# One-by-one row fetches by SyncE for half of the last group of a gather stage

## The diff under test

The first 8 tiles (1024 edges) of the last group are no longer gathered by GpSimd. SyncE loads their src indices into SBUF at the start of the stage, and in each of the groups 0 to 41 it reads 24 of them into registers, 8 at a time, and issues 24 DMAs of one row (512 bytes) each, from x to a buffer of its own, `early`; in group 42 it issues the 16 that are left. SyncE's loop over groups is unrolled. In the last group TensorE's order is another one: the product of the second half of group 47 comes after the first chunk, the loop product comes before the last two chunks, and the last half's product is made in two quarters of 4 tiles, each in a bank of its own. VectorE adds the loop product before the last full half.

```diff
+        early = sb("early", [P, TPP, D])
+        early_src = sb("early_src", [1, P * TPP], I32)
...
+        def early_rows(eng, r, n):
+            nodes = nc.values_load_multi_w_load_instructions(
+                early_src[0:1, r:r + n], engines=[eng.engine], min_val=0, max_val=N - 1,
+                skip_runtime_bounds_check_because="it is a node")[1]
+            for j in range(n):
+                eng.dma_start(early[(r + j) % P:(r + j) % P + 1, (r + j) // P, :], x[bass.ds(nodes[j], 1), :]).then_inc(early_in, 16)
+
+        def rows_of(g, h, t):
+            return early[:, t, :] if last(g, NG) and t < TPP else G[:, h, t, :]
...
+            EARLY, PART = 24, 8
+            FULL = P * TPP // EARLY
             def first_pass(g, h, use):
+                if 0 < g <= FULL:
+                    take(sp, early_in, 16 * EARLY)
                 take(sp, xw_free)
...
+                if g < FULL:
+                    for r in range(0, EARLY, PART):
+                        early_rows(sp, EARLY * g + r, PART)
+                elif g == FULL:
+                    early_rows(sp, EARLY * FULL, P * TPP - EARLY * FULL)
+                    take(sp, early_in, 16 * (P * TPP - EARLY * FULL))
+                    sp.sem_inc(early_x, 1)
+            sp.dma_start(early_src[0:1, :], src[(NG - 1) * GROUP:(NG - 1) * GROUP + TPP * P].rearrange("(o e) -> o e", o=1)).then_inc(early_nodes_in, 16)
+            sp.wait_ge(early_nodes_in, 16)
             sp.sem_inc(xw_free, 2)
-            first_pass(0, 0, 0)
-            first_pass(1, 1, 0)
-            with sp.Fori(1, NG // 2 - 1) as i:
-                first_pass(2 * i, 0, i)
-                first_pass(2 * i + 1, 1, i)
-            for g in range(NG - 3, NG):
+            for g in range(NG):
                 first_pass(g, g % 2, g // 2)
...
             def gather_x():
                 for g in range(NG):
                     for k in range(CPG):
-                        take(pool, g_free)
+                        if g == NG - 1 and k < CPG // 2:
+                            continue
+                        take(pool, g_free, 1 + CPG // 2 if g == NG - 1 and k == CPG // 2 else 1)
...
+                    if last(g, NG):
+                        scaled_sums(g, h, use, 0, (0,))
+                        take(pe, z_copied)
                         basis_product(1, False)
+                        turn_nodes()
+                        scaled_sums(g, h, use, 0, (1,), copied=False)
+                        loop_product()
+                        scaled_sums(g, h, use, 1, (0,))
                         take(pe, z_copied)
                         basis_product(0, False)
+                        scaled_sums(g, h, use, 1, (1,), copied=False)
+                        for quarter in range(2):
+                            take(pe, z_copied)
+                            basis_product(1, False, quarter)
...
-                take(dve, seg_ready)
-                for t in range(TPP):
-                    add_tile(last_starts[t], 1, t)
+                for quarter in range(2):
+                    take(dve, seg_ready)
+                    for t in range(TPC * quarter, TPC * (quarter + 1)):
+                        add_tile(last_starts[t], 1 - quarter, t)
```

More of the change, by code:

```diff
@@ L146, in gnn_kernel @@
         G = sb("G", [P, 2, TPG, D])
+        early = sb("early", [P, TPP, D])
+        early_src = sb("early_src", [1, P * TPP], I32)
+        early_x = early
         ohx = sb("ohx", [P, TPC, WIN])
@@ L260, in gnn_kernel @@
         act_self = sem("act_self")
-        pool_self = sem("pool_self")
         src_rows = sem("src_rows")
@@ L286, in gnn_kernel @@
         loop_done = sem("loop_done")
+        early_nodes_in = sem("early_nodes_in")
+        early_in = sem("early_in")
+        early_x = sem("early_x")
         x_gathered = [sem(f"x_gathered{i}") for i in range(2 * CPG)]
@@ L294, in gnn_kernel @@
         g_free = sem("g_free")
-        oh_ready = sem("oh_ready")
-        oh_free = sem("oh_free")
         seg_ready = sem("seg_ready")
@@ L471, in tile_windows @@
                 before()
-                with eng.Fori(0, TPG) as j:
-                    reach = eng.value_load(reaches[0:1, bass.ds(TPG * g + j, 1)], min_val=SPAN, max_val=SPAN * (NTW + 1) - 1)
-                    body(j, reach)
+                for t0, t1 in ((0, TPP), (TPP, TPG)):
+                    with eng.Fori(t0, t1) as j:
+                        reach = eng.value_load(reaches[0:1, bass.ds(TPG * g + j, 1)], min_val=SPAN, max_val=SPAN * (NTW + 1) - 1)
+                        body(j, reach, early if last(g, NG) and t0 == 0 else None)
         def least_dst(eng, reach):
@@ L725, in _, with scaled_sums @@
             pe.wait_ge(wide_ready, 1)
-            def scaled_sums(h, use, p, chunks=(0, 1), copied=True):
+            def scaled_sums(g, h, use, p, chunks=(0, 1), copied=True):
                 if 0 in chunks:
@@ L731, in scaled_sums @@
                     k = 2 * p + c
-                    reached(pe, "pe", x_gathered[CPG * h + k], 16 * TPC * (use + 1))
+                    if last(g, NG) and p == 0:
+                        if c == 0:
+                            pe.wait_ge(early_x, 1)
+                    else:
+                        reached(pe, "pe", x_gathered[CPG * h + k], 16 * TPC * (use + 1))
                     if copied:
@@ L735, in scaled_sums, with basis_product @@
                     for q in range(TPC):
-                        mm = pe.matmul(PS[:, 2 * c + q // 2, (q % 2) * ZW:(q % 2 + 1) * ZW], G[:, h, TPC * k + q, :],
+                        mm = pe.matmul(PS[:, 2 * c + q // 2, (q % 2) * ZW:(q % 2 + 1) * ZW], rows_of(g, h, TPC * k + q),
                                        soh[:, p, TPC * c + q, :, :].rearrange("p k n -> p (k n)"), start=True, stop=True)
                     mm.then_inc(z_ready, 1)
-            def basis_product(p, coef_too):
+            def basis_product(p, coef_too, quarter=None):
+                tiles = slice(0, TPP) if quarter is None else slice(TPC * quarter, TPC * (quarter + 1))
+                bank = 4 + (1 - quarter if quarter is not None else p)
                 take(pe, seg_free)
@@ L744, in basis_product @@
                 for b in range(B):
-                    mm = pe.matmul(PS[:, 4 + p, 0:TPP * TWIN], basis[:, b, :], zs[:, p, :, b, :],
+                    mm = pe.matmul(PS[:, bank, tiles.start * TWIN:tiles.stop * TWIN], basis[:, b, :], zs[:, p, tiles, b, :],
                                    start=(b == 0), stop=(b == B - 1), skip_group_check=True)
@@ L751, in whole_group, with tile @@
                     def whole_group():
-                        for k in range(CPG):
+                        for k in range(CPG // 2 if last(g, NG) else 0, CPG):
                             reached(pe, "pe", x_gathered[CPG * h + k], 16 * TPC * (use + 1))
+                        if last(g, NG):
+                            pe.wait_ge(early_x, 1)
                         pe.sem_inc(group_in, 1)
-                    def tile(j, reach):
+                    def tile(j, reach, _):
                         def further(i):
@@ L766, in one, with turn_nodes @@
                         tile_windows(pe, g, tile, whole_group)
-                    scaled_sums(h, use, 0)
-                    if not (isinstance(g, int) and g == 0):
-                        basis_product(1, False)
[L770 to L774, removed]
+                    def turn_nodes():
+                        reached(pe, "pe", x_in[h], 16 * (use + 1))
+                        take(pe, loop_done)
+                        pe.transpose(PS[:, 7, 0:P], xn[:, h, 0:D], ident[:, :]).then_inc(xwT_ps, 1)
@@ new lines, in loop_product @@
+                    def loop_product():
+                        take(pe, xwT_ready)
+                        pe.matmul(PS[:, 7, P:2 * P], loop_s[:, :], XT[:, bass.ds(g * TNODES, TNODES)], start=True, stop=True).then_inc(loop_ps, 1)
+                    if last(g, NG):
+                        scaled_sums(g, h, use, 0, (0,))
+                        take(pe, z_copied)
+                        basis_product(1, False)
+                        turn_nodes()
+                        scaled_sums(g, h, use, 0, (1,), copied=False)
+                        loop_product()
+                        scaled_sums(g, h, use, 1, (0,))
@@ L775, in one @@
                         take(pe, z_copied)
                         basis_product(0, False)
-                    else:
-                        scaled_sums(h, use, 1)
+                        scaled_sums(g, h, use, 1, (1,), copied=False)
+                        for quarter in range(2):
+                            take(pe, z_copied)
+                            basis_product(1, False, quarter)
+                    else:
+                        scaled_sums(g, h, use, 0)
+                        if not (isinstance(g, int) and g == 0):
+                            basis_product(1, False)
+                        turn_nodes()
+                        scaled_sums(g, h, use, 1)
@@ L779, in one @@
```

(37 more changed lines are left out.)

## What the kernel has to compute

```python
# layer 0: relational graph convolution (R = 32 relations, B = 8 bases)
W_rel = einsum('rb,bdf->rdf', w_comp, weight)
seg   = etype * N + dst
agg   = segment_sum(x[src] * norm, seg, R * N).reshape(R, N, D)
x     = layernorm(x + relu(einsum('rnd,rdf->nf', agg, W_rel) + h_bias + x @ loop_weight))
# layer 1: edge MLP with two batch norms, mean over the edges of each dst
e     = relu(bn0((x[dst] - x[src]) @ theta.T + x[src] @ phi.T))
e     = relu(bn1(e @ fc1.T))
x     = layernorm(x + relu(segment_sum(e, dst) / max(cnt, 1) + x))
```

## Baseline

| what | value |
|---|---|
| time, median of 3 | 2627.68 us (2626.86 to 2627.69) |
| the profiled execution's own time | 2630.16 us |
| its span | 2628.3 us |
| busy, TensorE matmul | 1889.7 us (72%) |
| busy, VectorE | 1354.7 us (52%) |
| busy, ScalarE | 619.5 us (24%) |
| busy, GpSimd | 1594.8 us (61%) |
| 60 to 980 us: TensorE granted clock, DMA share | 0.87, 0.26 to 0.27 |

### Its profile

How to read it: one execution, slowest core, us unless ns; L and a number is a source line. 1 busy time by engine, 2 the same in 40 slices (tenths; PEclk the granted TensorE clock), 3 DMA queues, 4 the chain that set the end, 5 groups by cost and what they waited for, 6 DMA issues and landing times. The chain is left out here.

```text
span 2628.3 us, 43471 instructions
## 1 busy us (share of the span) xinstructions
PE 1889.7 (72%) x10210; PEld 1456.7 (55%) x10211; DVE 1354.7 (52%) x3594; ACT 619.5 (24%) x981; POOL 1594.8 (61%) x1718
## 2 busy tenths in 40 slices
PE   4767676776777667676666666666665998999995
PEld 4767666665666667333333333333333434999994
DVE  5543444444344435654444444444444777777775
ACT  3211111111111114211111111111111665444443
POOL 6777777777777771777777777777777000910003
PEclk9988888889888888555555555555555999999998
DMA  4222222222222222543343343334333886344442
GB/s 105 73 69 67 71 63 73 71 63 72 71 63 72 67 55 74 163 132 112 113 130 113 112 126 116 113 112 131 113 112 114 274 283 233 123 149 144 144 145 64
DMA packets 131548, 295.73 MB, mean 113 GB/s; under 512 B 35837, under 2 KB 78354, under 8 KB 119200
## 3 DMA queue, kind: packets, MB, share of 16 engines
q1 hardware_dynamic: 73200, 140.32, 16.9%
q0 software_dynamic: 50176, 102.86, 15.7%
q10 hardware_dynamic: 8112, 51.91, 5.0%
HBM read 231.77 MB, written 63.18 MB: 112 GB/s over the span
## 5 line engine op out<-in xcount | busy, mean ns | idle before, releaser
L655 POOL DMA_INDIRECT G<-btab,srcT x784 | 741.5, 946 | 288.8 <-issue 180.2
L641 POOL DMA_INDIRECT G<-in_x,srcT x784 | 747.5, 953 | 246.8 <-issue 181.1
L736 PE MATMUL PS<-BIG,G 128*128 128x192 f32 x1568 | 355.6, 379 | 280.0 <-PEq L56 277.6
L845 PE MATMUL PS<-ident,G 128*128 128x128 f32 x784 | 213.0, 427 | 359.8 <-PEq L56 357.0
L736 PEld LDWEIGHTS PS<-BIG,G 128*128 128x128 f32 x1568 | 298.0, 219 | 313.2 <-issue 312.6
L845 PEld LDWEIGHTS PS<-ident,G 128*128 128x128 f32 x784 | 140.2, 217 | 453.4 <-issue 453.4
L985 ACT ACTIVATE BIG<-PS 128x768 f32<-128x768 f32 x196 | 159.0, 811 | 793.6 <-ACTq L56 793.6
L1240 DVE SCALAR_TENSOR_TENSOR BIG<-PS,dst0T,BIG 128x192 f32<-128x192 f32 x784 | 323.3, 415 | 9.9 <-issue 5.1
L745 PE MATMUL PS<-BIG 128*128 128x192 f32 x1568 | 326.8, 370 | 1.4 <-PEq L56 1.4
L1398 DVE TENSOR_SCALAR ohT<-PS,node_col 80x512 bf16<-80x512 f32 x196 | 146.3, 747 | 340.3 <-DVEq L56 337.8
L1040 ACT ACTIVATE BIG<-PS 128x512 f32<-128x512 f32 x196 | 117.1, 597 | 848.6 <-ACTq L56 848.6
(11 more groups left out here) (177 smaller groups left out, 1787.5 us busy)
## 6 DMA issues: line engine op xcount, KB each, us to landing
spill<-BIG ACTq DMA_DIRECT2D x49, 1024.0 KB
BIG<-spill SPq DMA_DIRECT2D x94, 512.0 KB, 5.4
BIG<-spill SPq DMA_DIRECT2D x47, 1024.0 KB, 4.9
G<-in_x,srcT POOLq DMA_INDIRECT x784
G<-btab,srcT POOLq DMA_INDIRECT x784, 2.5
typ_i<-in_edge_type SPq DMA_DIRECT2D x97, 128.0 KB
BIG<-atab SPq DMA_DIRECT2D x196, 60.0 KB
atab<-BIG SPq DMA_DIRECT2D x12, 384.0 KB, 3.0
```

Of the source, the lines that this page charges most:

```text
L641: nc.gpsimd.indirect_dma_start(out=G[:, g % 2, t, :], out_offset=None, in_=x, in_offset=bass.IndirectOffsetOnAxis(ap=srcT[:, TPG * g + t:T ...
L655: nc.gpsimd.indirect_dma_start(out=G[:, g % 2, t, :], out_offset=None, in_=btab[:, :], in_offset=bass.IndirectOffsetOnAxis(ap=srcT[:, TPG ...
L736: mm = pe.matmul(PS[:, 2 * c + q // 2, (q % 2) * ZW:(q % 2 + 1) * ZW], G[:, h, TPC * k + q, :], soh[:, p, TPC * c + q, :, :].rearrange("p ...
L845: pe.matmul(PS[:, 2 + k, q * TILE:(q + 1) * TILE], G[:, h, TPC * k + q, :], ident[:, :], start=(q == 0), stop=False, is_transpose=True, sk ...
```

## A guess before measuring

GpSimd bounds the first gather stage; eight gathers fewer save 10.1 us, but TensorE then limits: 15 us from 985.94, about 2 for copies, 1.7 for adds. Residual near 1005 against 1012.67, 7.7 us earlier: 2619.0 us, range 2614 to 2628.

## On the chip

The kernel needs nearly the same time, 0.29% less.

The changed kernel takes 2620.22 us (median of 12 runs, 2617.10 to 2621.51) against 2627.68 us (12 runs, 2624.82 to 2629.70): a ratio of 0.9971 with a 95% interval of 0.9962 to 0.9980, or 7.5 us faster. The profiled execution has a span of 2619.7 us.

The account below looks back on a forecast made before the run.

Parts of the forecast that it names:

- Eight gathers fewer bring the last gather forward by 10.1 us: First gather stage, on GpSimd: 8 gathers at 1.27 us each are saved, so the last gather comes 10.1 us earlier.
- The forecast's microsecond for late node windows: First groups of the first gather stage: later node windows may lose a microsecond.
- TensorE would then be the limit, with the residual near 1005 us: Last group: TensorE starts at 985.94 us, needs 15 us plus about 2; residual near 1005 us against 1012.67.
- Four adds of 1.7 us behind the last quarter: End of the first gather stage: four VectorE adds follow the last quarter product and bring 1.7 us before the residual.
- The last product at the higher clock, 2.76 us in place of 5.32: Last group's 16 matmuls: with TensorE kept busy they take 2.76 us instead of 5.32, already counted in the sum.
- The first products of the next stage (the centred products) 1 us faster: Start of the next stage: the first centred products may gain another 1 us.
- SyncE's rows hide: SyncE, each group: 24 row loads at 0.47 us and three register reads, about 14 us, hide in 20 us.
- The forecast's way to end slower, 1.0 us a row: SyncE needs 26 us a group, TensorE waits, 43 groups lose up to 6 us each: near 2870 us; slower, chance 0.14.

## Afterwards

### Why the prediction held, and where its steps were off

The forecast was 2619.0 us, in a range of 2614 to 2628, and 2620.2 us was measured. The main cause of the gain is that GpSimd, which paces the first gather stage at 1.25 us for each tile, has eight tiles less to gather, and that the tail behind the last gather is then limited by TensorE and VectorE instead: the last gather starts 9.1 us earlier (987.0 against 996.1 us), the residual, the first work of the next stage, 7.56 us earlier, and the kernel ends 7.5 us earlier. Some 5 of the 7.56 us are the change's own; 2.5 come from a slow product that the kernel before has in one trace and not in another. The forecast counted that product in, so its closeness is in part luck: timed again on one chip, the same two kernels were 4.2 us apart.

**Eight gathers fewer bring the last gather forward by 10.1 us: right, less 1 us.** The gathers kept their mean of 953 ns and the stage its pace. But the first gather started at 11.8 us instead of 10.8, ahead of all row fetches. The list of src nodes that it needs, issued at the same time, landed later; the same two kernels traced again on another chip have 12.0 against 10.9. The forecast's microsecond for late node windows is another thing and was not lost: SyncE issued the sixth window 21 us later than before, and the gathers kept their pace. Four traces of kernels with the long unrolled SyncE program start at 11.3 to 12.0 us and a fifth, with half of the rows, at 11.0, three without it at 10.8 to 10.9; that the program causes this is not shown.

**TensorE would then be the limit, with the residual near 1005 us: right in time (1005.11), and only partly right in kind.** TensorE took the last chunk (4 tiles) 9.6 us after its gather had started, where in the kernel before 4.2 to 4.4 us lie between the two, with a wait for the DMA. So some 5 us of the saved gathers bought nothing. Fetching only half the rows, for four gathers less, shows it: the last gather started 4.8 us later than with all of them (990.7 against 985.9 us), and the residual came 19.4 us after TensorE's first chunk of the last group with half of the rows and with all, where the kernel before, which waits for its last gather there, needs 25.2 and 26.7 us in two traces. With half the rows the kernel took 2618.50 us against 2622.49 of the kernel before.

**Four adds of 1.7 us behind the last quarter: too few.** The last half's product was split into two quarters of four tiles, so that only four adds should follow it. VectorE was still adding the half before when the first quarter's product was done (999.81 us); TensorE paused 1.05 us ahead of the second, and then all eight adds stood in a row, 3.0 us from the first to the last, the residual right behind. TensorE ended at 1002.86 us, as forecast (1003), and the residual came 2.25 us after it instead of 1.7: at the very end VectorE is the limit. With the old order and single last product, and the eight gathers less, the residual came 19.6 us after TensorE's first chunk of the last group, against 19.4 with the new order, so the traces show next to no gain from the order once the gathers are out of the way. The times do not settle it: that kernel took 2621.09 us against 2622.49 (ratio 0.9996, interval 0.9987 to 1.0005), 2.6 us more than the one with the new order and half of the rows, and why is open. With all gathers in place the new order alone brought the residual to 1006.9 us, against 1009.4 in the kernel before on another chip, and the time to 2620.06 us against 2622.49, a ratio of 0.9993 whose interval reaches 1. So neither part alone is clear of the noise in time; together they are.

**The last product at the higher clock, 2.76 us in place of 5.32: seen, but not owed to the change.** The changed kernel's last full product took 2.84 us, its two quarters 1.92 and 2.00. But the kernel before, traced again, also ran its last product in 2.84 us, and its residual started at 1009.4 us; the changed kernel's there at 1003.9. That is 5.5 us at the residual where the first pair of traces shows 7.56, and a ratio of 0.9982 (0.9973 to 0.9991), 4.2 us in the medians, against 0.9971 (0.9962 to 0.9980). The forecast took one trace's slow product for a property of the kernel. The share of the gain that lasts is likely nearer 5 us than 7.5. How often the kernel before falls to the lower clock there is open, as only two of its executions were traced; between the two sets of runs its median moved by 5.3 us and that of the changed kernel by 2.1, as it would if the slow product were common in the first set. That is not shown, and the traced execution that has it took 2630.16 us, more than any of the twelve timed ones, which speaks against it. The Trainium skill, in TensorE: Matmul & The Clock Gate, section Part 1: The HAM clock gate, says that the number of slow matmuls at the start of one and the same kernel varies from run to run. The traces show such a variation here in a tail (5.32 and 2.84 us for the same 16).

**The first products of the next stage (the centred products) 1 us faster: no.** Their first 64 matmuls took 10.02 us against 9.91 before. In the second trace of the changed kernel they ran at a granted clock of 1.00, and the stretch from the residual to the second stage's first gather took 31.8 us instead of 34.4; in the first trace 34.5. This clock, too, goes its own way from one execution to the next.

**SyncE's rows hide: right, as far as the time can tell.** A row took 0.49 us against a forecast of 0.47, 24 rows 11.8 us of a group of 20.5, with 5.6 us to spare; only the first ten groups had no such slack, and the gathers did not wait for them. With the rows fetched and not used the gathers took 951 ns in the mean and the time was 1.0006 (0.9997 to 1.0015) of before. The forecast's way to end slower, 1.0 us a row, would have needed twice that: it was read from two loads with one register read each, while here eight reads are made ahead of eight loads. Its price was also added up wrong: 43 groups at 6 us are 258 us, which makes 2886 us and not 2870.

### What to carry to other kernels

When the engine that paces a stage gets less to do, ask at the stage's last item how long the other engines need behind it, and take away only what that leaves: here 5 us, four gathers of eight. An idle queue can take work over one small DMA at a time if issue time times count fits into its slack; read both from the trace before, and look at the start of the stage too, where other work may still be catching up. And before a slow instruction in a tail is counted as gain, look at a second trace of the same kernel, since its clock may be that execution's alone.

### What the runs showed of the hardware

Two sets of runs of the same kernel differed by 5.3 us in their medians (2627.68 and 2622.34 us), as much as the change brings. One traced execution of each, with spans of 2628.3 and 2623.0 us, shows where these two differ: 0.6 us in the first gather stage and 2.1 us in the second (979.5 and 977.4 us from its first to its last gather, with medians of 947 and 944 ns for one), and 2.8 us in the tail between, by the clock. All other stretches agree within 0.2 us. A gather's time thus differs from one set of runs to another, whether by the chip or otherwise, and only kernels timed together can be compared at this size.
